# Query projection one slot later, and constant matrix products in the first batch of a fused retention, attention and expert kernel

## What was changed

The retention query projection of the next batch moves from the end of slot 16 to slot 17 (TensorE and ScalarE). Its multiplication by cosine and sine moves from slot 18 to 19 (VectorE), its high and low parts from slot 19 to slot 0 of the next pass (ScalarE and GpSimd), and its sum is made at the end of slot 19. Ahead of pass 0 the transposition of the first keys moves into slot 0, with its copy, and has bank 2 in place of bank 1. A new helper, `keep_clock`, multiplies the identity by `w_vg` into a bank whose next use overwrites it: 10 times ahead of pass 0, once in each of its slots 0 to 3, and once in slots 9, 10, 11, 13, 14 and 15. VectorE, with `keys_copy(0)` gone from its start, writes the constants in `vt` right after the first query is turned.

```diff
--- before.py
+++ after.py
@@ -51,6 +51,7 @@
 LAG = 8
 CS = 9
 GAPS = (8, 16)
+FIRST_WAIT = 10
 VALUES = (("v0",), ("v1", "st0"), ("st1", "st2"), ("g0", "g1"))
 WB = 2
 LN_EPS, RMS_EPS, GN_EPS = 1e-5, 1e-6, 1e-5
@@ -124,7 +125,7 @@
 
     A, Bs, C, ahead = 0 <= i < B, 1 <= i <= B, i >= 2, i < B - 1
     b, c = i - 1, i - 2
-    front = [("aq", 0), ("ak", 1), ("rq", 0), ("kT", 1)]
+    front = [("aq", 0), ("ak", 1), ("rq", 0), ("kT", 1 if i >= 0 else 2)]
     uses = []
     if i < 0:
         uses += [("xnT", 2), ("hT", 3), ("rk", 6)]
@@ -632,6 +633,12 @@
                               rqp[r, g % 2, c * P:(c + 1) * P])
                 ins_.then_inc(*full(use))
 
+            def keep_clock(b, use, count):
+
+                pe.wait_ge(*bank_free(use, b))
+                for _ in range(count):
+                    mm(bankof(use), ident[:], w_vg[:])
+
             def ret_sums(b, h, joined):
 
                 g, m = divmod(h, HG)
@@ -831,7 +838,7 @@
                     if A and 0 < s < NT:
                         value_step(i, VALUES[s][0])
                     if A and s == 0:
-                        pe.wait_ge(*bank_read("kT", i - 1))
+                        pe.wait_ge(*bank_read("kT" if i else "ak", i - 1))
                         max_scores(i, s, 1)
                     if Bs and s == 5:
                         residual(i)
@@ -845,8 +852,12 @@
                     if ahead and s == 16:
                         project(i + 1, "aq", w_aq, hT)
                         project(i + 1, "ak", w_ak, hT)
+                    if ahead and s == 17:
+                        project(i + 1, "rq", w_rq, xnT)
                     if has_down:
                         down(of_last, last_unit)
+                    if i == 0 and LAG < s < H and s % NT:
+                        keep_clock(i, f"rs{s - NT}", 1)
                     if scores:
                         att_scores(i, of, m, 1)
                     if A and s >= NT and lean(i, s):
@@ -866,11 +877,13 @@
                         transposed_scaled(i + 1)
                     if ahead and s == 8:
                         project(i + 1, "rk", w_rk, xnT)
-                    if ahead and s == 16:
-                        project(i + 1, "rq", w_rq, xnT)
                     if ahead and s == 17:
                         keys_transposed(i + 1)
+                    if i == 0 and s == 0:
+                        keys_transposed(0)
                     if A and s < NT:
+                        if i == 0:
+                            keep_clock(i, VALUES[s][-1], 1)
                         value_step(i, VALUES[s][-1])
                     if scores:
                         att_pv(i, of, m, s >= LAG)
@@ -889,10 +902,10 @@
                 if use == "rq":
                     pe.wait_ge(loaded_act.sem, 16 * n_loads[loaded_act])
                 project(0, use, w, source)
-            keys_transposed(0)
             pe.wait_ge(centred.sem, 6)
             pe.wait_ge(inited.sem, 11)
             pe.wait_ge(late_loaded.sem, 16 * n_loads[late_loaded])
+            keep_clock(0, VALUES[0][0], FIRST_WAIT)
             iterations(pe, iteration)
 
 
@@ -963,7 +976,7 @@
 
             def keys_copy(b):
                 v.wait_ge(*bank_full("kT", b - 1))
-                v.tensor_copy(kd[:], bankof("kT").rearrange("p (i d) -> p i d", i=NT)).then_inc(*read("kT"))
+                v.tensor_copy(kd[:], bankof("kT", b - 1).rearrange("p (i d) -> p i d", i=NT)).then_inc(*read("kT", b - 1))
 
             def states(b, c):
                 use = f"st{c}"
@@ -1181,12 +1194,14 @@
                         ret_mask(i, s - NT)
                     if has_unit:
                         up(units, unit)
-                    if ahead and s == 18:
+                    if ahead and s == 19:
                         query_turned(i + 1)
                     if Bs and s == 8:
                         router_top(b)
                     if A and s < H and s % NT == NT - 1:
                         maxima(i, s // NT)
+                    if i == 0 and s == 0:
+                        keys_copy(0)
                     if A and s == 0:
                         values(i, 0)
                     if A and s == 1:
@@ -1222,7 +1237,6 @@
             centre_value_weights()
             low_parts(0)
             query_turned(0)
-            keys_copy(0)
             v.memset(vt[:, :, :, 0:OU - 1], 0.0).then_inc(inited.sem, 1)
             v.memset(vt[:, :, :, OU - 1:OU], 1.0).then_inc(inited.sem, 1)
             v.wait_ge(inited.sem, 11)
@@ -1475,12 +1489,11 @@
                             broadcast(b, e)
                     if ahead and s == 8:
                         key_biased(i + 1)
-                    if ahead and s == 16:
+                    if ahead and s == 17:
                         query_biased(i + 1)
-                    if ahead and s == 17:
                         key_high(i + 1)
-                    if ahead and s == 19:
-                        query_high(i + 1)
+                    if A and i and s == 0:
+                        query_high(i)
 
             ld(w_rq[:], ins["Wq"])
             for dst, name in ((cos_q, "cos_q"), (sin_q, "sin_q")):
@@ -1638,9 +1651,6 @@
                         weight(units, unit)
                     if ahead and s == 18:
                         key_low(i + 1)
-                    if ahead and s == 19:
-                        query_sum(i + 1)
-                        query_low(i + 1)
                     if i == 0 and s == 4:
                         norms(1)
                     if A and i + 2 < B and s == 15:
@@ -1649,6 +1659,8 @@
                         square(i, s // NT - 2)
                     if Bs and s == 0:
                         square(b, G - 1)
+                    if A and i and s == 0:
+                        query_low(i)
                     if C and s == 13:
                         gated(c)
                     if C and s == 14:
@@ -1661,6 +1673,8 @@
                         scale(i, {11: 0, 13: 1, 19: 2}[s])
                     if Bs and s == 1:
                         scale(b, G - 1)
+                    if ahead and s == 19:
+                        query_sum(i + 1)
 
             def weights_low():
```

## The computation

```python
def retention(x):                      # B, S, D = 16, 512, 128; H = 16, key_dim 8, head_dim 16
    q = x @ Wq + bq                    # the projection that the diff calls "rq"
    k = (x @ Wk + bk) * scaling        # "rk"
    v, g = x @ Wv + bv, x @ Wg + bg    # the products with w_vg
    qr = q * cos + rotate_every_two(q) * sin
    kr = k * cos + rotate_every_two(k) * sin
    qk = einsum('bhsd,bhtd->bhst', qr, kr) * mask
    out = einsum('bhst,bhtd->bhsd', qk / clip(abs(qk.sum(-1)), 1), v)
    return (silu(g) * groupnorm(out)) @ Wo + bo

def block(X):
    h = rmsnorm(X); q, k, v = h @ wq, h @ wk, h @ wv        # "aq", "ak", "av"
    X = X + softmax(q k^T / sqrt(8)) v @ wo                 # per head
    h2 = rmsnorm(X); w = top-2 router weights of h2
    return X + shared(h2) + sum_e w[e] * swiglu_e(h2)

xn = layernorm(x)
out = x + retention(xn) * silu(block(xn))
```

## Baseline

| what | value |
|---|---|
| median of 3 runs | 2083.49 us (2078.85 to 2089.22) |
| the profiled execution, its own time | 2083.27 us |
| its span in the trace | 2081.2 us |
| TensorE busy | 1963.1 us, 94% of the span |
| VectorE busy | 1577.7 us, 76% |
| ScalarE busy | 1025.7 us, 49% |
| GpSimd busy | 908.7 us, 44% |
| mean granted TensorE clock | 0.962 |
| TensorE busy from 1000 to 1120 us, and its clock | 117.30 of 120 us, 0.99 |
| TensorE busy from 110 to 120 us, and its clock | 6.99 of 10 us, 0.78 |
| TensorE waits from 200 to 1940 us, the four sums shown: rsc, hid, arena, Os | 18.3, 11.5, 5.2, 3.7 us |
| chain of waits, whole span | TensorE 82%, VectorE 7%, ScalarE 4%, issue 4% |

### Its profile

How to read it: one execution, slowest core, us unless ns; L and a number is a source line. 1 busy time by engine, 2 the same in 40 slices (tenths; PEclk the granted TensorE clock), 3 DMA queues, 4 the chain that set the end, 5 groups by cost and what they waited for, 6 DMA issues and landing times.

```text
span 2081.2 us, 36538 instructions
## 1 busy us (share of the span) xinstructions
PE 1963.1 (94%) x13344; PEld 1090.6 (52%) x13344; DVE 1577.7 (76%) x2770; ACT 1025.7 (49%) x1655; POOL 908.7 (44%) x904
## 2 busy tenths in 40 slices
PE   4778999999999999999999999999999999999997
PEld 1435555465555555555555555555555555555544
DVE  4647788686877868688786878878687887868745
ACT  3345555555454555545455554555555455554542
POOL 4222544535354352545435354543535454342445
PEclk7578999999999999999999999999999999999999
DMA  7122231413223141331414123141422314132102
GB/s 234 42 72 80 69 110 54 148 55 106 85 75 114 53 140 48 106 100 53 136 49 131 62 92 105 47 149 51 129 65 83 100 58 148 49 116 63 51 26 61
DMA packets 131873, 182.77 MB, mean 88 GB/s; under 512 B 22512, under 2 KB 51696, under 8 KB 131696
## 3 DMA queue, kind: packets, MB, share of 16 engines
q1 hardware_dynamic: 111824, 145.56, 23.2%
q10 hardware_dynamic: 19872, 34.88, 5.5%
HBM read 107.74 MB, written 64.23 MB: 83 GB/s over the span
## 4 chain that ended last, share of the span: by engine, by line
PE 82%; DVE 7%; issue 4%; ACT 4%; POOL 1%; DMA 1%; SPq 0%; POOLq 0%; ACTq 0%; DVEq 0%
PE psum L569 76%; PE psum L575 4%; DVE mx L1021 2%; PE psum L731 2%; ACT arena L1331 2%; DVE hid L1119 2%; DVE rsc L982 2%; ACT hid L1404 1%; POOL hid L1626 0%; ACT rows_T L1321 0%; ACT Os L1335 0%; DVE state L975 0%; DVE ctxt L1046 0%; DMA rot<-rot 0%; DVE rec L1044 0%
## 5 line engine op out<-in xcount | busy, mean ns | idle before, releaser
L1331 ACT ACTIVATE arena<-psum 128x1024 f32<-128x1024 f32 x512 | 524.6, 1025 | 474.6 <-PE psum L569 472.3
L1021 DVE TENSOR_REDUCE mx<-psum 128x2 f32<-128x1024 f32 x512 | 624.7, 1220 | 106.8 <-PE psum L569 101.5
L1626 POOL TENSOR_TENSOR hid<-hid,wbc 128x512 f32<-128x512 f32 x256 | 340.6, 1333 | 539.9 <-DVE hid L1125 515.3
L1119 DVE SCALAR_TENSOR_TENSOR hid<-hid,psum 128x512 f32<-128x512 f32 x288 | 197.1, 684 | 173.8 <-ACT hid L1404 173.5
L569 PE MATMUL psum<-hid,w_down 128*128 128x512 f32 x576 | 297.6, 598 | 2.9 <-POOL hid L1626 2.2
L569 PE MATMUL psum<-arena,vt 128*26 128x512 f32 x2048 | 288.3, 637 | 6.9 <-ACT arena L1331 6.9
L569 PE MATMUL psum<-aqp,akp 26*128 26x512 f32 x1024 | 259.6, 503 | 16.4 <-ACT arena L1331 16.1
L1578 POOL TENSOR_TENSOR gn<-gn,neghalf 128x16 f32<-128x16 f32 x64 | 186.1, 2908 | 190.2 <-DVE gn L1006 190.2
L569 PE MATMUL psum<-akp,aqp 24*128 24x512 f32 x1024 | 265.3, 509 | 2.6 <-DVE vt L1227 2.6
L569 PEld LDWEIGHTS psum<-aqp,akp 26*128 26x128 f32 x1024 | 95.9, 184 | 274.5 <-issue 150.1
L1125 DVE TENSOR_TENSOR hid<-hid,psum 128x512 f32<-128x512 f32 x288 | 195.7, 679 | 29.5 <-PE psum L569 28.8
(11 more groups left out here) (179 smaller groups left out, 2950.8 us busy)
## 6 DMA issues: line engine op xcount, KB each, us to landing
wbc<-d_w ACTq DMA_DIRECT2D x128, 256.0 KB, 3.4
aqp<-d_aq SPq DMA_DIRECT2D x256, 48.0 KB
akp<-d_ak SPq DMA_DIRECT2D x256, 48.0 KB
d_rk<-rot SPq DMA_DIRECT2D x48, 256.0 KB, 3.8
d_rq<-rot SPq DMA_DIRECT2D x48, 256.0 KB, 3.1
rqp<-d_rq SPq DMA_DIRECT2D x256, 48.0 KB
rkp<-d_rk SPq DMA_DIRECT2D x256, 48.0 KB
d_aq<-aq_hi SPq DMA_DIRECT2D x32, 256.0 KB, 3.0
```

What stands on the lines that cost most here:

```text
L1021: v.tensor_reduce(mx[:, i, h:h + 2], pair(use, b), AX_X, ALU.max).then_inc(*read(use, b))
L1119: v.scalar_tensor_tensor(t, t, 1.0, bankof(f"ga{u}", b), ALU.add, ALU.mult).then_inc(*read(f"ga{u}", b))
L1331: a.activation(PT[:, k:k + 2, :], pair(use), ACT.Exp).then_inc(*read(use))
L1626: p.tensor_tensor(t, t, wbc[:, e % WB, :], ALU.mult).then_inc(hidw.sem, 1)
```

## On the chip

The kernel now needs 1.0% less time.

The changed kernel takes 2061.26 us (2060.79 to 2063.14, 4 runs) against 2082.40 us (2078.85 to 2089.22, 4 runs) for the kernel before: a ratio of 0.9896, with a 95% interval of 0.9870 to 0.9923. The profiled execution took 2061.47 us and has a span of 2059.4 us.

A forecast was written before the change was run, and what follows sets the result against it. TensorE was taken to bound the kernel from pass 2 on, leaving the half-clock first batch to gain: 9 - 4 - 12 - 6 = -13 us, the move counted 0, so 2070 us, with a range of 2059 to 2085.

The forecast's parts named there:

- the move is worth nothing, 2 us either way: From pass 2 on, moving the query projection by a slot removes no work and almost no wait: 0, 2 us either way.
- the later low part of the query leaves over 10 us until slot 4: In each pass, making the query's low part 6 us later still leaves well over 10 us until slot 4 reads it.
- the 10 products begin near 34.4 us, take 12 to 13 us and delay slot 0 to about 47 us: Ahead of pass 0, two or three cold products and the rest warm start slot 0 near 47 us, not 37.7: 9 us lost.
- the clock stays at half through them, for 20.8 us: Strongest way to the other side: the 10 products ahead of pass 0 run cold, slot 0 starts 17.5 us late, kernel 2096 us.
- the state step of 4.91 us gets out from under GpSimd's start-up work, for 4 us: In pass 0, the delayed state step falls behind GpSimd's long start-up work, which gives about 4 us back.
- slots 1 to 7 give back 12 us at a warm clock: In pass 0, PE-bound slots of nearly 7 us shrink to below 5 at a warm clock: about 12 us back.
- the products of slots 8 to 19 give 6 us: In pass 0, products fill the wait for the exponentials, 1 us or less for each of some eight slots: 6 us.

## Afterwards

### Why the time fell inside the range and the sum behind it failed

The forecast was 2070 us, with a range of 2059 to 2085 us; measured were 2061.26 us. That this lies inside the range is luck. The constant products were to bring 13 us and brought 3.7 us in the trace, and the move, put at 0, brought 22.5 us; 4.4 us were lost again in the last pass and behind it.

The main cause of the outcome is TensorE's clock in slot 17 of nearly every pass. Before the change it fell there to half (0.50 from 1116 to 1118 us), and a pass with such a fall took 122.8 us instead of 121.2 us. With the query projection in slot 17 it does not fall, and a pass takes 121.0 us. Over the passes from slot 4 of pass 1 to slot 4 of pass 15 the trace gives 22.5 us for this, where the whole kernel gained 21.8 us. With the move alone, and no constant product anywhere, the kernel took 2060.11 us, and the kernel before, run beside it, 2087.35 us. With the projection left in slot 16 and one useless product put in slot 17, it took 2067.25 us against the same 2087.35 us. With the constant products of the first batch and the projection left in slot 16, it took 2079.38 us, and the falls stayed in 10 of 13 passes. Filling slot 17 thus takes the falls away, and nothing else tried does.

**That the move is worth nothing, 2 us either way: wrong, and by the largest term.** The step that failed is "TensorE is busy 117.30 of 120 us at a clock of 0.99, so moving the projection has almost no wait to take away". It is true of the sum of the waits: 33.4 us before and 33.6 us after, from 260 to 1880 us, though two waits in slot 17 (0.28 and 0.55 us) went and one of 0.74 us came in slot 16. But a clock of 0.99 over 120 us was read as full, and it is not. The missing hundredth is one fall in nearly every pass, in the same slot every time, that costs 1.6 us (122.8 against 121.2 us); 12 of them by slot 4 of pass 15 are 19 us. The other 0.2 us a pass, 3 us in all, is the difference between a pass without a fall before and one after (121.2 and 121.0 us), and comes with the new order. Windows of the size of a slot over one pass would have shown 0.72 beside 1.00.

**That the later low part of the query leaves over 10 us until slot 4: held.** It starts 21.9 us ahead of ScalarE's tanh of the gates, which runs once in slot 4 of every pass, instead of 28.2 us.

**That the 10 products begin near 34.4 us, take 12 to 13 us and delay slot 0 to about 47 us: held within 2 us.** The products began at 35.4 us, took 10.7 us, and slot 0 started at 46.0 us; slot 4 came 9.1 us later than before. They were priced at 1.02 us each, the duration of one alone; behind one another they cost less, as the product at 46.98 us takes 1.02 us and the next group starts 0.86 us after it. That the clock stays at half through them, for 20.8 us, did not happen.

**That the state step of 4.91 us gets out from under GpSimd's start-up work, for 4 us: wrong.** It took 4.75 us, where the next such step took 0.50 us. GpSimd's splitting of the weights stands behind the low part of the key, which waits for the key transposition, and the change moved that transposition into slot 0. So GpSimd's long work moved from 42.6 to 49.9 us, along with the step.

**That slots 1 to 7 give back 12 us at a warm clock: wrong.** The clock did not last. It was 0.99 from 40 to 60 us and 0.50 from 60 to 80 us: it fell at 59.5 to 60 us, inside a wait of 4.25 us for the stretched state step, the one that the sum had taken away. From the first attention maxima to slot 4 it took 23.5 us after 22.7 us before, and from there to the start of slot 8 18.4 us in both.

**That the products of slots 8 to 19 give 6 us: counted wrong, and the clock left out.** The sum took 1 us or less of filled wait for each of some eight slots; only six, 9 to 11 and 13 to 15, hold a product. What these change is the clock. From slot 8 of pass 0 to slot 4 of pass 1 the kernel took 86.5 us instead of 99.3 us, 12.8 us less, at a clock of 1.00 around 115 us instead of 0.78. How much of this comes in every run is open: with the same products and the projection left in slot 16, the stretch from slot 4 of pass 0 to slot 4 of pass 1 was only 5.6 us shorter than before in the one trace there is, at a clock of 0.91 from 100 to 140 us.

Without the first 10 products most of the gain is still there (from slot 4 of pass 0 to slot 4 of pass 1 it took 106.78 us, against 104.89 us with them and 117.73 us before), and the kernel took 2051.91 us, 9 us less than with them; the two were measured at different times, but their profiled spans, 2049.8 and 2059.4 us, differ by as much. So the first 10 cost about what was forecast for them, and bring back about 2 us.

The remaining +4.4 us was in no term. From slot 4 of pass 15 to the end every kernel without falls in the passes took 195.3 to 195.5 us, and the two with falls took 191.1 us. In the first 180 us of that end the clock was 0.91, 0.92, 0.86 and 0.97 in four windows of 20 us after, and 0.91 in one before. After the change two falls stand there that were not there before, about 25 and 80 us behind the tanh of pass 15; the second is where slot 17 stood in the passes before, and pass 15, with no next batch, has no projection to put into it. Why these two appear with the change was not tried and stays open.

The Trainium skill, "TensorE: Matmul & The Clock Gate", section "A second HAM failure mode: psum-queue depth-cycling", says that short idle moments between groups of products can be frequent enough to swing the clock. This case's trace agrees in kind: around the fall TensorE waited 0.28 and 0.55 us, and was busy 5.17 of 6 us.

What stays open is which property of slot 17 lets the clock fall. With the move alone TensorE was busy 5.22 of 6 us there and the clock held; before, it was busy 5.17 us, and it fell in 11 passes and held in two. Filling the slot is shown to be enough; whether the place of the waits, their number or the kind of product decides was not separated. The whole change and the move alone were not run side by side, and their medians, 2061.26 and 2060.11 us, are closer than the 8 us spread of the move alone. What is shown is that the constant products without the first 10, together with the later key transposition, add to the move: run side by side, 2051.91 us (2050.53 to 2057.41) against 2060.11 us (2057.69 to 2065.74). How these 8 us divide between the products of slots 0 to 3, those of slots 9 to 15 and the transposition was not separated.

### What to carry to other kernels

In a kernel bound by TensorE, read the granted clock in windows no longer than one step of the loop, and compare the times of equal passes: a mean of 0.99 hid a fall in nearly every pass, and these together were worth 1% of the kernel. Where the falls stand in the same place each time, move work that is needed anyway into that place before adding work that is not. Constant products paid in the slots of pass 0 where waits recur (slot 4 to slot 4 took 11 us less with them than with the move alone, the kernel 8 us less); the 10 behind the last wait ahead of the work were paid nearly in full (9 us).

### What the runs showed of the hardware

- The same stretch, with TensorE busy 5.17 of 6 us, was followed by a clock of 0.72 over 6 us in one pass and of 1.00 in the next, an equal pass. The kernel before ranged over 16 us in 13 runs (2077.7 to 2093.8), the changed one over 2.4 us in 4 runs; the move alone, which has no such falls either, ranged over 8 us in 4 runs, so the narrow range is not shown to come from their absence.
- One useless product a pass, 1.02 us long, made the kernel 0.9% faster (ratio 0.9914, 0.9883 to 0.9944), because a fall of the clock cost 1.6 us and the product nothing that can be seen: passes took 121.2 us with it, as did the passes without a fall before.
- In the kernel before, TensorE's first products of 512 columns, at 14.9 and 16.8 us behind two short groups of transpositions, took 2.08 and 1.91 us, and the one at 19.6 us took 1.02 us for the same shape. Behind the wait of 14.9 us in the changed kernel the granted clock was 0.50 from 36 to 38 us, with TensorE busy on the constant products, and 1.00 from 40 us on. The Trainium skill, "TensorE: Matmul & The Clock Gate", section "Part 1: The HAM clock gate", says that the idle engine stands at half clock and that activity releases it; the trace agrees. The granted clock printed for the first 20 us is 1.00 although the first projection there took 2.08 us, so at the very start of a trace the duration of a known product is the better witness.
- A warm clock was lost again in the next long wait: 10.7 us of dense products gave 0.99 from 40 to 60 us, TensorE then waited 4.25 us from 57.9 us on, the clock fell at 59.5 to 60 us, and it was 0.50 from 60 to 80 us though TensorE was busy 17.09 of these 20 us.
